# x split before the later weights, a new global order, and the routing split on VectorE in every group

## What was changed

The table ORDER is replaced as a whole. At its start, the split of x (A0.xt:0, A0.xt:1) and the small transposes stand ahead of the weights' split, q:0 and q:1 stand ahead of the sign of the feed-forward weights (sign) and the scales (cs), and the split of the output weights (ow) stands behind the keys. The remaining steps of the four groups are interleaved in another way, too; each step itself is what it was. UNREAD names other steps: 89 products in all instead of 94. The routing split of the groups 0, 1 and 2, which GpSimd executed at step rt, is executed by VectorE at step rr, as it already was in group 3; GpSimd's function for it is gone.

```diff
 ORDER = steps("""
-    C0.w:0 C0.w:1 C0.w:2 C0.w:3 C0.w:4 B0.cp:0 B0.cp:1 C0.cs C0.sign A0.xt:0 A0.xt:1 C0.small C0.vs C0.ow A0.q:0
-    A0.q:1 A0.ldq:0 A0.v:1 A0.q:2 A0.q:3 A0.ldk:0 A0.ldk:1 A0.ldq:1 B0.ctx:0 A0.v:0 A1.xt:0 A1.xt:1 A1.q:0 A1.q:1
-    C0.swt:2 C0.swt:3 A0.s:0,0 A0.s:0,1 C0.swt:1 C0.swt:0 A0.s:0,2 A0.s:0,3 A0.s:0,4 A0.s:0,5 A0.s:0,6 A0.s:0,7
-    C0.vb A0.mt:0 A0.s:1,0 A0.s:1,1 A0.s:1,2 A0.s:1,3 A0.s:1,4 A0.s:1,5 A0.st:0,0 C0.csd A0.s:1,6 A0.s:1,7 A0.xb
-    A0.st:0,1 A0.st:0,2 A0.pv:0,0 A0.st:0,3 A0.pv:0,1 A0.st:0,4 A0.pv:0,2 A0.pv:0,3 A0.mt:1 A0.st:0,5 A0.st:0,6
-    C0.rows A0.pv:0,4 A0.st:0,7 A1.ldq:0 A0.ot:0,0 A0.pv:0,5 A0.pv:0,6 A0.pv:0,7 A0.st:1,0 A0.ot:0,1 A0.st:1,1
...
+    A0.xt:0 C0.small A0.xt:1 C0.w:0 C0.w:1 B0.cp:0 C0.w:2 C0.w:3 C0.vs C0.w:4 A0.q:0 A0.q:1 A0.ldq:0 C0.sign B0.cp:1
+    C0.cs B0.ctx:0 A0.v:1 A0.q:2 A0.q:3 A0.v:0 A1.xt:0 A1.xt:1 C0.swt:2 A0.ldk:0 A0.ldq:1 A0.ldk:1 C0.mask C0.swt:3
+    C0.ow A1.q:0 A1.q:1 C0.swt:1 A0.s:0,0 A0.s:0,1 A0.s:0,2 A0.s:0,3 A0.s:0,4 A0.s:0,5 A0.s:0,6 C0.swt:0 A0.s:0,7
+    C0.vb A0.mt:0 A0.s:1,0 A0.s:1,1 C0.rows A0.s:1,2 A0.s:1,3 A0.s:1,4 A0.s:1,5 A0.st:0,0 A0.s:1,6 A0.s:1,7
+    A0.st:0,1 A0.st:0,2 A0.xb A0.pv:0,0 A0.st:0,3 A0.pv:0,1 A0.st:0,4 A0.pv:0,2 A0.pv:0,3 A0.mt:1 A0.st:0,5
+    A0.st:0,6 A0.pv:0,4 A0.st:0,7 A0.ot:0,0 A0.pv:0,5 A0.pv:0,6 A0.pv:0,7 A0.st:1,0 A0.ot:0,1 A0.st:1,1 B0.ldc:0
+    A0.st:1,2 A0.pv:1,0 A0.ct:0 A1.ldq:0 A0.lc A0.st:1,3 B0.ctx:1 A0.st:1,4 A0.pv:1,1 C0.csd A0.pv:1,2 A0.op:0
+    A0.n1:0 A0.pv:1,3 A0.st:1,5 A0.st:1,6 A0.pv:1,4 A0.st:1,7 A1.ldq:1 A0.ot:1,0 A0.pv:1,5 A0.pv:1,6 A0.pv:1,7
...
-UNREAD = {('A', 1, 'q', 0): 3, ('A', 0, 's', 0, 4): 2, ('A', 0, 's', 1, 2): 3, ('B', 0, 's', 0, 3): 2,
-          ('B', 0, 's', 0, 4): 3, ('B', 0, 'mt', 0): 8, ('A', 1, 's', 0, 5): 2, ('A', 1, 'mt', 0): 2,
...
+UNREAD = {('A', 0, 'v', 1): 1, ('A', 1, 'q', 0): 1, ('A', 0, 's', 0, 0): 6, ('A', 0, 's', 0, 3): 1,
+          ('A', 0, 's', 1, 2): 2, ('A', 0, 's', 1, 5): 2, ('A', 0, 'st', 0, 0): 2, ('A', 0, 'st', 1, 0): 1,
...
+          ('B', 3, 'mt', 0): 12, ('B', 3, 'st', 0, 0): 5, ('B', 3, 'pv', 1, 0): 1, ('B', 3, 'rt', 0): 1,
...
@@ -615,19 +614,6 @@
                 pool.wait_ge(steps_done, base + 3)
                 pool.tensor_tensor(np_[:, b, 2, :], nr[:, 0, :], np_[:, b, 1, :], ALU.subtract).then_inc(parts_done, 1)
 
-            def split_routes(i, b):
-
-                rb.wait_emptied(pool, i, "rt", b)
-                if i == 0:
-                    pool.wait_ge(ld_zeros, 1)
-                pool.tensor_copy(es[:, b, 0:3, 0:E], el[:, b, :].rearrange("p (o e) -> p o e", o=1).broadcast_to([P, 3, E])).then_inc(route_split[b], 1)
-                pool.wait_ge(route_split[b], 4 * i + 1)
-                pool.tensor_tensor(er[:, b, :], el[:, b, :], es[:, b, 0, 0:E], ALU.subtract).then_inc(route_split[b], 1)
-                pool.wait_ge(route_split[b], 4 * i + 2)
-                pool.tensor_copy(es[:, b, 3:5, 0:E], er[:, b, :].rearrange("p (o e) -> p o e", o=1).broadcast_to([P, 2, E])).then_inc(route_split[b], 1)
-                pool.wait_ge(route_split[b], 4 * i + 3)
-                pool.tensor_tensor(es[:, b, 5, 0:E], er[:, b, :], es[:, b, 3, 0:E], ALU.subtract).then_inc(route_split[b], 1)
-
             def rstd(n, mv, rs, stats, step_done, done):
 
                 pool.wait_ge(stats, 3 * n + 3)
@@ -699,8 +685,6 @@
                     if i == 0:
                         pool.wait_ge(ld_fb, 16)
                     pool.tensor_tensor(x2[:, b, :], x2[:, b, :], fbias[:], ALU.add).then_inc(x2_biased[b], 1)
-                elif thread == "B" and name == "rt" and i < LAST:
-                    split_routes(i, step[1])
                 elif thread == "C" and name == "cs":
                     pool.wait_ge(ld_cs, 32)
                     pool.tensor_copy(cs_parts[:, 0], cs_raw[:]).then_inc(cs_split, 1)
@@ -1047,14 +1031,15 @@
 
                     b = step[1]
                     rb.wait_emptied(dve, i, "rt", b)
-                    if i == LAST:
-                        dve.tensor_copy(es[:, b, 0:3, 0:E], el[:, b, :].rearrange("p (o e) -> p o e", o=1).broadcast_to([P, 3, E])).then_inc(route_split[b], 1)
-                        dve.wait_ge(route_split[b], 4 * i + 1)
-                        dve.tensor_tensor(er[:, b, :], el[:, b, :], es[:, b, 0, 0:E], ALU.subtract).then_inc(route_split[b], 1)
-                        dve.wait_ge(route_split[b], 4 * i + 2)
-                        dve.tensor_copy(es[:, b, 3:5, 0:E], er[:, b, :].rearrange("p (o e) -> p o e", o=1).broadcast_to([P, 2, E])).then_inc(route_split[b], 1)
-                        dve.wait_ge(route_split[b], 4 * i + 3)
-                        dve.tensor_tensor(es[:, b, 5, 0:E], er[:, b, :], es[:, b, 3, 0:E], ALU.subtract).then_inc(route_split[b], 1)
+                    if i == 0:
+                        dve.wait_ge(ld_zeros, 1)
+                    dve.tensor_copy(es[:, b, 0:3, 0:E], el[:, b, :].rearrange("p (o e) -> p o e", o=1).broadcast_to([P, 3, E])).then_inc(route_split[b], 1)
+                    dve.wait_ge(route_split[b], 4 * i + 1)
+                    dve.tensor_tensor(er[:, b, :], el[:, b, :], es[:, b, 0, 0:E], ALU.subtract).then_inc(route_split[b], 1)
+                    dve.wait_ge(route_split[b], 4 * i + 2)
+                    dve.tensor_copy(es[:, b, 3:5, 0:E], er[:, b, :].rearrange("p (o e) -> p o e", o=1).broadcast_to([P, 2, E])).then_inc(route_split[b], 1)
+                    dve.wait_ge(route_split[b], 4 * i + 3)
+                    dve.tensor_tensor(es[:, b, 5, 0:E], er[:, b, :], es[:, b, 3, 0:E], ALU.subtract).then_inc(route_split[b], 1)
                     dve.tensor_tensor(rl[:, b:b + 1], sl[:, b:b + 1], sl[:, b:b + 1], ALU.mult).then_inc(route_made[b], 1)
                     dve.wait_ge(route_made[b], 2 * i + 1)
                     dve.reciprocal(rl2[:, b:b + 1], rl[:, b:b + 1]).then_inc(route_made[b], 1)
```

More of the change, by code:

```diff
@@ L113 @@
-    B3.st:1,7 B3.ot:1,0 B3.pv:1,1 B3.n2:0 B3.cx:0,0 B3.cx:0,1 B3.ot:1,1 B3.rl:0 B3.rt:0 B3.n2:1 B3.cx:1,0 B3.cx:1,1
-    B3.rr:0 B3.rl:1 B3.is:0,0 B3.rt:1 B3.is:0,1 B3.rr:1 B3.os:0 B3.is:1,0 B3.is:1,1 B3.os:1 B3.ff:0,0 B3.ff:0,1
-    B3.ff:1,0 B3.ff:1,1 B3.n3:0 B3.n3:1
-""")
-UNREAD = {('A', 1, 'q', 0): 3, ('A', 0, 's', 0, 4): 2, ('A', 0, 's', 1, 2): 3, ('B', 0, 's', 0, 3): 2,
[10 rows of a table removed]
+    A0.xt:0 C0.small A0.xt:1 C0.w:0 C0.w:1 B0.cp:0 C0.w:2 C0.w:3 C0.vs C0.w:4 A0.q:0 A0.q:1 A0.ldq:0 C0.sign B0.cp:1
+    C0.cs B0.ctx:0 A0.v:1 A0.q:2 A0.q:3 A0.v:0 A1.xt:0 A1.xt:1 C0.swt:2 A0.ldk:0 A0.ldq:1 A0.ldk:1 C0.mask C0.swt:3
@@ new lines @@
+    A0.n1:0 A0.pv:1,3 A0.st:1,5 A0.st:1,6 A0.pv:1,4 A0.st:1,7 A1.ldq:1 A0.ot:1,0 A0.pv:1,5 A0.pv:1,6 A0.pv:1,7
+    B0.xt:0 B0.ldx:0 B0.ldc:1 A0.ot:1,1 A1.q:2 A0.ct:1 A1.q:3 A1.ldk:0 A0.op:1 A0.n1:1 A1.v:1 A1.ldk:1 B0.s:0,0
+    B0.s:0,1 B0.s:0,2 B0.s:0,3 B0.s:0,4 B0.xt:1 B0.s:0,5 B0.s:0,6 B0.s:0,7 A1.v:0 A1.s:0,0 B0.sd:0,0 B0.mt:0
+    A1.s:0,1 A1.s:0,2 A1.s:0,3 A1.s:0,4 A1.s:0,5 A1.s:0,6 A1.s:0,7 B0.sd:0,1 B0.sd:0,2 B0.st:0,0 B0.st:0,1 A1.s:1,0
+    A1.s:1,1 A1.s:1,2 A1.lc B0.sd:0,3 B0.sd:0,4 B0.st:0,2 B0.st:0,3 B0.sd:0,5 B0.ldx:1 B0.sd:0,6 B0.st:0,4 A1.mt:0
@@ new lines @@
+    A1.s:1,3 A1.s:1,4 A1.s:1,5 B0.pv:0,0 B0.sd:0,7 A1.s:1,6 A1.xb A1.s:1,7 B0.st:0,5 B0.st:0,6 B0.st:0,7 A1.st:0,0
+    B0.s:1,0 A1.st:0,1 B0.s:1,1 A1.mt:1 B0.ot:0,0 B0.pv:0,1 B1.cp:0 B0.s:1,2 A1.pv:0,0 A1.st:0,2 A1.st:0,3 B0.ot:0,1
+    A1.st:0,4 B1.ctx:0 A1.pv:0,1 B1.ldc:0 A1.pv:0,2 A1.pv:0,3 B0.s:1,3 B0.n2:0 A1.st:0,5 B0.s:1,4 B0.s:1,5 A1.st:0,6
+    A1.st:0,7 A1.pv:0,4 A1.pv:0,5 A1.st:1,0 A1.st:1,1 A1.pv:0,6 B0.cx:0 B0.s:1,6 A1.ot:0,0 B0.rl:0 A1.pv:0,7
+    A1.st:1,2 B0.rt:0 B0.s:1,7 A1.ot:0,1 A2.xt:0 A2.xt:1 B0.rr:0 A1.pv:1,0 A1.pv:1,1 B0.sd:1,0 A1.pv:1,2 B0.mt:1
@@ new lines @@
+    A1.ct:0 B0.is:0 A1.st:1,3 B0.os:0 A2.q:0 B0.st:1,0 A1.op:0 B0.sd:1,1 B0.sd:1,2 B0.sd:1,3 A1.n1:0 B0.st:1,1
+    B0.st:1,2 B0.st:1,3 B0.sd:1,4 B0.sd:1,5 A2.q:1 B0.pv:1,0 B0.st:1,4 B0.st:1,5 B1.xt:0 B1.ldx:0 A1.pv:1,3 B0.ff:0
+    B0.sd:1,6 B0.sd:1,7 B0.st:1,6 B0.st:1,7 A1.st:1,4 A1.st:1,5 A2.ldq:0 B0.ot:1,0 B0.pv:1,1 A1.pv:1,4 A1.st:1,6
+    A1.st:1,7 B0.n3:0 B0.ot:1,1 B1.cp:1 B0.n2:1 A2.q:2 A2.q:3 B0.cx:1 A2.lc A2.ldk:0 A2.ldk:1 B1.s:0,0 B1.s:0,1
+    A1.ot:1,0 A1.pv:1,5 A1.pv:1,6 A1.pv:1,7 B0.rl:1 B0.rt:1 A1.ot:1,1 B1.s:0,2 B1.s:0,3 A1.ct:1 B1.s:0,4 B1.s:0,5
@@ new lines @@
+    B0.rr:1 B1.ctx:1 B0.is:1 A1.op:1 A2.ldq:1 B0.os:1 B1.s:0,6 B1.s:0,7 A2.v:0 A1.n1:1 A2.s:0,0 A2.s:0,1 B1.mt:0
+    A2.s:0,2 A2.s:0,3 B1.ldc:1 B1.xt:1 A2.s:0,4 B1.ldx:1 B0.ff:1 B1.sd:0,0 B1.sd:0,1 B1.sd:0,2 B1.st:0,0 B1.st:0,1
+    B1.sd:0,3 B1.sd:0,4 B1.st:0,2 A2.s:0,5 A2.s:0,6 A2.s:0,7 A2.s:1,0 B1.st:0,3 B1.sd:0,5 B1.sd:0,6 A2.s:1,1
+    B1.st:0,4 B1.sd:0,7 B1.pv:0,0 A2.mt:0 A2.s:1,2 A2.s:1,3 A2.s:1,4 B1.st:0,5 A2.s:1,5 B1.st:0,6 B1.st:0,7 A2.xb
+    B1.ot:0,0 A2.s:1,6 A2.s:1,7 B1.pv:0,1 B1.s:1,0 A2.st:0,0 A2.st:0,1 B2.cp:0 A2.st:0,2 B1.ot:0,1 A2.pv:0,0
@@ new lines @@
```

(25 more changed lines are left out.)

7 lines of the change are left out of this document (added), and 16 rows, old and new, of the table UNREAD.

## What the kernel has to compute

```python
def attn(x, qkvw, qkvb, ow, ob):            # 32 heads of 16
    q, k, v = heads(x @ qkvw + qkvb)
    probs = softmax(einsum('bhqd,bhkd->bhqk', q, k) / sqrt(16))
    return merge(einsum('bhqk,bhkd->bhqd', probs, v)) @ ow + ob

def xattn(q, ctx, mask):                    # 32 query heads, 8 key/value heads of 16
    probs = softmax(einsum('bsgrd,btgd->bgrst', q, ctx) / sqrt(16) + mask)
    return einsum('bgrst,btgd->bsgrd', probs, ctx)

def ffn(x, weight, bias, gate_w, in_channel_scale, out_channel_scale):
    routing = softmax(x @ gate_w.T)         # 8 experts
    return (x * (routing @ in_channel_scale)) @ sign(weight).T * (routing @ out_channel_scale) + bias

x = layernorm(x + attn(x, ...))
x = layernorm(x + xattn(x, ctx_1024, mask))
x = layernorm(x + ffn(x, ...))
```

## Where the time went without the edit

| | before |
|---|---|
| time, median of 3 runs | 360.46 us (358.07 to 361.7) |
| the profiled execution: its own time | 356.85 us |
| the profiled execution: span, mean granted TensorE clock | 355.1 us, 0.953 |
| TensorE busy | 304.2 us (86%) |
| VectorE busy | 254.0 us (72%) |
| ScalarE busy | 190.6 us (54%) |
| GpSimd busy | 140.8 us (40%) |
| chain that ended last, by engine | PE 50%, DVE 19%, ACT 9%, DMA 8%, issue 7%, POOL 3% |
| TensorE busy by tenths, first 8 of 40 slices of 8.9 us | 6 0 7 9 7 9 8 8 |
| granted clock by tenths, first 8 slices | 9 6 5 9 9 6 9 9 |

### Profiler output for the unedited kernel

The page is one execution under the profiler, slowest core; times in us unless marked ns, Lnnn a source line. Parts: engine busy times, 40 slices in busy tenths (PEclk is TensorE's granted clock), DMA queues, the critical chain, the costliest instruction groups (busy, mean ns, idle before and its releaser), DMA issues.

```text
span 355.1 us, 7860 instructions
## 1 busy us (share of the span) xinstructions
PE 304.2 (86%) x2748; PEld 225.8 (64%) x2748; DVE 254.0 (72%) x847; ACT 190.6 (54%) x387; POOL 140.8 (40%) x244
## 2 busy tenths in 40 slices
...
GB/s 271 372 159 2 148 180 205 118 153 107 152 248 174 86 32 9 52 273 234 167 145 78 39 34 178 155 170 209 148 32 7 64 74 131 128 5 23 9 3 59
DMA packets 26456, 42.87 MB, mean 121 GB/s; under 512 B 7517, under 2 KB 18409, under 8 KB 24113
## 3 DMA queue, kind: packets, MB, share of 16 engines
...
...
## 4 chain that ended last, share of the span: by engine, by line
PE 50%; DVE 19%; ACT 9%; DMA 8%; issue 7%; POOL 3%; SPq 2%; POOLq 0%; DVEq 0%; ACTq 0%
PE bank_a L1137 6%; PE bank_a L1139 6%; PE bank_a L1138 6%; DMA fraw<-in_L_ffn_weight_dram 4%; PE bank_a L1248 4%; DVE nma L932 3%; PE bank_b L1326 3%; PE bank_a L1262 3%; PE bank_b L1306 3%; PE bank_b L1144 3%; PE bank_a L1151 2%; DVE qkp L928 2%; PE bank_b L1317 2%; DMA scr_q<-qkp 2%; DVE masked L1015 2%
## 5 line engine op out<-in xcount | busy, mean ns | idle before, releaser
L792 ACT ACTIVATE pa<-bank_a 128x512 f32<-128x512 f32 x64 | 35.5, 601 | 15.8 <-PE bank_a L1248 15.0
L1015 DVE CUSTOM_DVE_ANT_0 masked<-bank_b,mraw 128x128 bf16<-128x128 f32 x192 | 42.4, 285 | 0.9 <-PE bank_b L1306 0.7
L932 DVE TENSOR_REDUCE nma<-bank_a 128x4 f32<-128x512 f32 x64 | 40.0, 680 | 2.5 <-PE bank_a L1231 2.3
L1137 PE MATMUL bank_a<-xH,wH 128*128 128x256 f32 x128 | 37.8, 296 | 0.5 <-DVE xL L913 0.3
L1138 PE MATMUL bank_a<-xL,wH 128*128 128x256 f32 x128 | 36.6, 286 | 0.0
L1139 PE MATMUL bank_a<-xH,wL 128*128 128x256 f32 x128 | 36.5, 285 | 0.0
L923 DVE SCALAR_TENSOR_TENSOR qr<-bank_a,bqk,qkp 128x256 f32<-128x256 f32 x32 | 14.0, 477 | 30.9 <-ACT qkp L763 30.9
L798 ACT ACTIVATE pb<-bank_b 128x512 f32<-128x512 f32 x55 | 30.8, 606 | 8.0 <-PE bank_b L1317 6.0
L657 POOL TENSOR_TENSOR qkp<-qr,qkp 128x512 bf16<-128x512 f32 x16 | 18.6, 1163 | 38.0 <-DVE qkp L928 38.0
L763 ACT ACTIVATE qkp<-bank_a,bqk 128x256 bf16<-128x256 f32 x32 | 13.3, 470 | 34.5 <-PE bank_a L1139 23.4
L783 ACT ACTIVATE bank_b<-mT 128x512 f32<-128x512 f32 x48 | 27.4, 610 | 2.2 <-DVE x2T L1093 1.6
...
## 6 DMA issues: line engine op xcount, KB each, us to landing
...
```

The source lines that it names most:

```text
L792: act.activation(pa[:, n % NP, :], pa_bank(i, *step)[:], ACT.Exp, scale=HD ** -0.5).then_inc(*ra.is_empty(i, *step))
L932: dve.tensor_reduce(nma[:, b, 4 * j:4 * j + 4], pa_bank(i, *step)[:].rearrange("p (m t) -> p m t", m=KT), AX.X, ALU.max, negate=True).then ...
L1015: last = dve.tensor_tensor_reduce(masked[:, part * P:(part + 1) * P], pb_bank(i, *step)[:, r * P:(r + 1) * P], mraw[:], -1.0, -LOWEST, ALU ...
L1137: pe.matmul(dst, lh, rh, start=kt == 0, stop=False)
```

## Measured

Run time went up by 2.0%.

The changed kernel takes 367.42 us (median of 4 runs, 366.61 to 368.08), the kernel before 360.17 us beside it. The ratio is 1.0204, with a 95% interval of 1.0147 to 1.0261: slower by some 7 us.

What follows compares the result with a forecast made beforehand. The prediction saw little in flight before the first scores, and a middle with VectorE close to as busy as TensorE. It summed 360.5 less 11 (earlier first scores) plus 2 (VectorE's added splits) to about 351.5 us, range 344 to 359.5.

Steps and rivals of the forecast that it cites:

- The start of the kernel: Way to the first self-attention scores: x split at about 7 us, first scores some 11 us earlier, near 47 us.
- the lead is carried to the end: Later groups: nearly the same work lies ahead, so they start earlier by about the 11 us gained at the first scores.
- The new interleaving: Later groups: their new order of steps may give or take 3 us; not counted in the sum.
- The step that failed: VectorE's middle: 24 more split instructions, 4.1 us, perhaps 2 us reaching the end; routing chain no longer.
- The rival: Later groups bound by VectorE: waits on its routing splits eat the lead, reordered last group adds some; 366 us, slower 0.07.

## Review

### Why the prediction was wrong

The kernel was forecast to take 351.5 us, within 344 to 359.5, with a chance of 0.07 for slower by over 1%. It takes 367.42 us, 2.0% more than before.

**The main cause.** The routing split of the groups 0 to 2 (four small instructions that cut the routing's exponentials into bf16 parts) went from GpSimd to VectorE, to the place of the routing step rr in its order. There it stands in the queue behind work that it does not depend on, at most places the masked score maxima of the cross-attention. TensorE comes to the transpose of the parts earlier than VectorE gets to making them, waits 13.9 us in all (7 waits, the longest 3.5 us) where it waited 0.4 us, and behind four of these waits it runs for a while at a granted clock of 0.50, half of full speed. With the split alone moved back to GpSimd the kernel takes 347.69 us (ratio 0.970, 0.9668 to 0.9732). With the move to VectorE alone, made to the kernel before, it takes 374.92 us (ratio 1.0465, 1.0391 to 1.0539). The two parts of the change pull against each other. The new order with its unread products gives 3%; the move costs 4.7% in the old order and some 5% (18 us) in the new one, and so it wins.

**The start of the kernel was read rightly.** The forecast was the first scores some 11 us earlier, near 47 us, since x is split at once and ScalarE goes from the attention weights straight to the queries. They start at 48.44 us instead of 58.11, 9.7 us earlier. In two kernels with the same start but the split elsewhere or the old order behind it they started at 47.68 and 46.99 us.

**That the lead is carried to the end was right in the main.** It was taken as a shift of all later work, 11 us. The new start alone, in front of the old order, has its first scores 11.1 us earlier and takes 350.15 us, 8.1 us less than the 358.24 us of the kernel before beside it: some 3 us of the lead are lost on the way. The new interleaving, put at nothing give or take 3 us, and the new unread products gave 2.5 us more, as the new order with the split on GpSimd takes 347.69 us. The two misses cancel, so that the forecast's 11 us fit the measured 10.6 us of the new order partly by luck.

**The step that failed: that moving the split costs VectorE 4.1 us of work, of which perhaps 2 us reach the end, and that the routing chain gets no longer.** Instead of 2 us the move cost 16.7 us by itself (374.92 against 358.24 us). The work was sized rightly (24 instructions of 0.17 us). The chain did get longer: in the second half of group 0 the exponentials were there at 159.3 us and the split of them began at 163.51 us, where GpSimd had begun 0.15 us behind them. The price is not the work. It is the time between the moment when the input is ready and the moment when VectorE's queue comes to it. With the split still on VectorE but placed at step rt, right behind the maximum of the logits, the kernel takes 352.02 us instead of 367.42 us. The mistake was to size the move by its duration, which was read from the last group, where VectorE already did the split at rr. The last group does not show the price: no score maxima stand between rt and rr in its order, and TensorE waits only 0.4 us for the parts there, before and after the change.

**It could be read from the trace of before.** VectorE already had one instruction at step rr in every group, the square of the routing sum (L1058). In group 0, second half, it started at 169.37 us, while TensorE did the transpose of rr at 166.61 us: VectorE came 2.76 us too late.

```profile
166.61 0.22 PE L1350 MATMUL bank_b<-idb,es_parts 128*96 128x128 bf16 x1
169.37 0.15 DVE L1058 TENSOR_TENSOR rl<-sl 128x1 f32<-128x1 f32 x1
```

For the six places, in order of time, the same difference is 0.91, 2.76, 0.55, 1.67, -0.31 and 0.12 us. The four instructions of a split and the step to the transpose take 0.92 us (163.51 to 164.43 us after the change). Adding that to each gives 1.83 + 3.68 + 1.47 + 2.59 + 0.61 + 1.04 = 11.2 us of waits. Measured at these six places with the move alone: 12.0 us (1.77 + 3.52 + 1.56 + 2.44 + 1.47 + 1.23), and with the last group's 0.45 us the 12.4 us of the profile.

The Trainium skill, page "TensorE: Matmul & The Clock Gate", section "Architectural detail: the array is 16× 32×32, not 1× 128×128", says that the queues of ScalarE and VectorE are strictly first in, first out. The trace agrees for VectorE: the parts' input was ready at 159.3 us and its cast ran at 163.51 us, behind work that did not depend on it.

**The wait costs more than its length.** Against the kernel with the split on GpSimd, the changed kernel's span is 18.8 us longer; its waits for the parts are 12.6 us longer, and for the same 2731 matmuls TensorE is busy 7.8 us longer. Between 60 and 340 us the granted clock was at its lower level for 27 us, against 7 us with the split on GpSimd. 17 of these 27 us lie behind the four waits of 2.4 to 3.5 us; the other 10 us, from 325 to 336 us, lie behind none of them. In the second half of group 0, behind a stretch of 4.4 us in which it was busy 0.91 us, its granted clock was 0.68, 0.50 and 0.91 in the next three stretches, 5.6 us in all, and a projection matmul took 0.63 us instead of 0.40. When the waits were filled with products that nobody reads, the clock stayed at 1.00 in all of that time, the late 10 us too, and the ratio to the kernel before fell from 1.0204 to 1.0008, some 7 us, with 49 matmuls more. The same page, section "What's actually happening", says that the clock gate lets TensorE run at half rate when it has been idle; the granted clock of 0.50 behind the wait agrees.

**The rival was named and priced too low.** The prediction gave, as the strongest way to end slower, that VectorE holds the routing splits in its own order and the lead is eaten by waits on it, at 366 us. The first half of this is what happened, except that it is TensorE that waits at the routing's transpose. But it was argued from groups bound by VectorE and not from the split's place in the queue (VectorE's busy time rose by 2.0 us only), and so ending slower by over 1% had a chance of 0.07. That its 366 us lie so near the measured 367.42 us is in part luck: it also counted a loss from the reordered last group, and the new order showed none in all.

**What is left open.** What set off the low clock from 325 to 336 us was not shown, only that it is absent where the waits are filled. VectorE has 4.1 us of instructions more, but its busy time rose by 2.0 us only (256.0 against 254.0 us); which of its other work got shorter was not looked at. How much of the 1.1% between the split on VectorE at rt and the split on GpSimd is VectorE's added work and how much its 2.8 us of waits for ScalarE was not separated. Nor was the small gain of the new interleaving split from that of the moved unread products.
